# One branch for large counts of the early sums, expert weights by mask and product, keys and queries by thirds of the nodes

**Profile.** The page is one execution under the profiler, slowest core; times in us unless marked ns, Lnnn a source line. Parts: engine busy times, 40 slices in busy tenths (PEclk is TensorE's granted clock), DMA queues, the critical chain, the costliest instruction groups (busy, mean ns, idle before and its releaser), DMA issues.

```text
span 1111.8 us, 22526 instructions
## 1 busy us (share of the span) xinstructions
PE 1010.5 (91%) x7852; PEld 750.3 (67%) x7852; DVE 690.7 (62%) x1948; ACT 437.1 (39%) x1001; POOL 175.4 (16%) x322
## 2 busy tenths in 40 slices
PE   3999999979888889798799859999999999999997
PEld 1444556656666666588678559955877778777775
DVE  7899834199999999992032323313666567566653
ACT  4433521123444444454121213323554545545452
POOL 2000000023545555453010100000000000000000
PEclk9999999999999999899899969999999999999999
DMA  4600010000000000200000062310000000000000
GB/s 139 149 1 1 1 58 1 11 11 11 11 9 9 9 9 9 76 12 2 4 1 2 1 152 47 70 23 1 1 10 9 9 0 9 9 9 9 9 0 19
DMA packets 24208, 25.73 MB, mean 23 GB/s; under 512 B 11109, under 2 KB 15461, under 8 KB 24143
## 3 DMA queue, kind: packets, MB, share of 16 engines
q1 hardware_dynamic: 24142, 24.82, 8.5%
HBM read 18.41 MB, written 2.56 MB: 19 GB/s over the span
## 4 chain that ended last, share of the span: by engine, by line
PE 74%; DVE 14%; ACT 5%; issue 4%; DMA 1%; DVEq 1%; POOL 0%; SPq 0%; ACTq 0%; POOLq 0%
PE ps L1644 14%; PE ps L1637 14%; PE ps L1916 7%; PE ps L1901 6%; PE ps L1657 4%; PE ps L1876 4%; PE ps L1535 3%; PE ps L1546 3%; PE ps L1714 3%; PE ps L1500 3%; PE ps L1877 3%; DVE nmax L1433 3%; PE ps L1607 2%; ACT adj L996 2%; PE ps L1509 2%
## 5 line engine op out<-in xcount | busy, mean ns | idle before, releaser
L996 ACT ACTIVATE adj<-ps,nmax 125x226 f32<-125x226 f32 (+3 forms) x160 | 123.5, 776 | 143.8 <-DVE nmax L1433 74.8
L1433 DVE TENSOR_REDUCE nmax<-ps 125x1 f32<-125x1250 f32 x80 | 115.6, 1445 | 34.9 <-PE ps L1877 33.9
L1901 PEld LDWEIGHTS ps<-ident,adj 125*125 125x125 f32 x800 | 119.5, 189 | 17.4 <-issue 0.5
L1901 PE MATMUL ps<-ident,adj 125*125 125x125 f32 x800 | 128.9, 276 | 0.7 <-DVE regB L1449 0.3
L1637 PE MATMUL ps<-wD,colB 128*125 128x512 f32 x200 | 91.3, 599 | 6.1 <-ACT regB L1011 4.4
L1876 PE MATMUL ps<-adj,regA 128*125 128x512 f16 (+2 forms) x240 | 86.2, 360 | 2.7 <-ACT adj L996 2.6
L1877 PE MATMUL ps<-adj,regA 128*125 128x512 f16 (+2 forms) x240 | 81.7, 341 | 0.0
L734 POOL COPY adj<-rinv 125x512 f32<-125x512 f32 x10 | 6.1, 613 | 453.6 <-DVE rinv L1471 453.6
L1637 PEld LDWEIGHTS ps<-wD,colB 128*125 128x125 f32 x200 | 36.3, 189 | 49.3 <-issue 43.2
L1273 DVE FIND_INDEX8 i<-v,work 125x8 uint32<-125x256 f32 x160 | 63.9, 416 | 0.0
L1271 DVE MAX8 v<-work 125x8 f32<-125x256 f32 x160 | 55.9, 411 | 12.6 <-ACT work L852 12.6
(11 more groups left out here) (243 smaller groups left out, 2133.1 us busy)
## 6 DMA issues: line engine op xcount, KB each, us to landing
xres<-in_x SPq DMA_DIRECT2D x10, 250.0 KB
adj<-adj SPq DMA_DIRECT2D x8, 312.5 KB, 6.0
out_x<-adj SPq DMA_DIRECT2D x10, 250.0 KB
regA<-in_x SPq DMA_DIRECT2D x1, 2000.0 KB
regA<-adj SPq DMA_DIRECT2D x4, 312.5 KB, 4.1
wA<-in_Wl0T SPq DMA_DIRECT2D x1, 1024.0 KB, 13.5
wB<-in_Wr0T SPq DMA_DIRECT2D x1, 1024.0 KB, 6.1
wC<-in_Wl1T SPq DMA_DIRECT2D x1, 1024.0 KB, 22.0
```

Source lines behind the costliest of these rows:

```text
L996: nc.scalar.activation(probs[h % 2][:, lo:hi], psScore(h % 2)[:, lo:hi], ACT.Exp, bias=nmax[0:ROWS, h:h + 1], accum_out=psum_p[0:ROWS, i, ...
L1433: nc.vector.tensor_reduce(nmax[0:ROWS, h:h + 1], psScore(h % 2), X, ALU.max, negate=True).then_inc(a_max, 1)
L1901: last = tr(psTP[bank][:, ROWS * (k - lo):ROWS * (k - lo + 1)], probs[h % 2][:, ROWS * k:ROWS * (k + 1)], idr)
```

**Timings so far.**

| of the profiled execution | |
|---|---|
| its own time | 1113.84 us |
| span | 1111.8 us |
| mean granted TensorE clock | 0.975 |
| busy: PE / PEld / DVE / ACT / POOL | 1010.5 / 750.3 / 690.7 / 437.1 / 175.4 us |
| window 360 to 395 us (expert pipeline): PE / DVE / ACT / POOL busy | 32.13 / 33.85 / 18.53 / 16.29 us of 35 |
| window 640 to 660 us: PE busy, granted clock | 7.32 us of 20, 0.50 |
| keys (first to last product) | 655.7 to 693.4 us |
| queries (first to last product) | 693.5 to 729.1 us |

**Task.**

```
x = x + sage(N(x))       # two mean-of-neighbours convolutions, 21250 edges, relu
x = x + peer(N(x))       # product-key experts:
    q       = z @ w_q * c
    sim     = q . keys                       # 2 x 8 heads x 256 keys
    v0,i0   = top_k(sim[0],16); v1,i1 = top_k(sim[1],16)
    scores,idx = top_k(v0[:,None] + i0[None,:], 16)      # of 16 x 16 cells
    h       = gelu(q . weight_down[idx]) * softmax(scores)
    out     = h @ weight_up[idx]
h = N(x); x = x + relu((h + sum_of_neighbours(h)) @ W1 + b1) @ W2 + b2
h = N(x)                 # the router picks one of three attention weight sets
k = h @ wk; q = h @ wq; v = h @ wv           # 8 heads of 64
x = x + softmax(q k^T / 8) v @ wo
```

**Patch.** It has three parts. The cells that were chosen used to be marked with -3.0e38 and turned into weights by one VectorE operation (is less or equal, times). Now they are marked with -1.5 * 2^125, ScalarE makes a 0-or-1 mask of them (relu of scale and bias) and GpSimd multiplies it with the exponentials; the order of work on ScalarE, GpSimd and TensorE within a step changes with it (the queries' eviction comes first on ScalarE, the product `back` stands before `sage_sum` on TensorE, `coefficients` runs one step earlier). The low-half terms of the first seven neighbour sums stand in one branch in place of seven. Keys and queries are made in units of 128 outputs by 417 (or 416) nodes with four banks, the first four units going through the weights piece by piece as these arrive.

```diff
-REPLACED = -3.0e38
-TAKEN = -1.0e38
+REPLACED = -1.5 * 2.0 ** 125
+MASK_SCALE = -(2.0 ** -125)
...
+THIRDS = [(0, 417), (417, 834), (834, NODES)]
+UNITS = len(THIRDS) * FC
...
-        psKQ = [cols(1), cols(3)]
+        KQ_BANKS = (1, 2, 3, 4)
...
+        def unit(u):
+
+            lo, hi = THIRDS[u // FC]
+            return ps[:, KQ_BANKS[u % FC], 0:hi - lo], u % FC, slice(lo, hi)
...
-                                         ).then_inc(arrived, 16)
+                                         ).then_inc(arrived[f], 16)
                     repeated(wA, "wk", wk_in)
...
-            for part in range(2):
-                n = TILES // 2 * (part + 1)
-                at = slice(NODES // 2 * part, NODES // 2 * (part + 1))
-                sp.wait_ge(k_high, n + FREE)
-                sp.wait_ge(k_low, n + FREE)
+            for n, (lo, hi) in enumerate(THIRDS):
+                at = slice(lo, hi)
+                sp.wait_ge(k_high, FC * (n + 1) + FREE)
+                sp.wait_ge(k_low, FC * (n + 1) + FREE)
                 for k in (key_h, key_l):
                     kk = k.rearrange("p (c e) n -> p e c n", e=2)
                     sp.dma_start(kk[64:128, 0, :, at], kk[0:64, 0, :, at]).then_inc(k_crossed, 16)
                     sp.dma_start(kk[0:64, 1, :, at], kk[64:128, 1, :, at]).then_inc(k_crossed, 16)
...
+            def chosen(t, k):
+
+                hs = slice(4 * k, 4 * k + 4)
+                g.wait_ge(p_mask, 2 * t + k + 1)
+                g.wait_ge(p_exp, 2 * t + k + 1 + FREE)
+                nc.gpsimd.tensor_tensor(left[0:ROWS, hs, :], left[0:ROWS, hs, :], grid[0:ROWS, hs, :], ALU.mult
+                                        ).then_inc(p_weight, 1)
...
@@ -698,24 +712,26 @@
                 if there(t - 2):
                     pair_scores(t - 2, 0)
                     pair_scores(t - 2, 1)
-                if there(t - 3):
-                    coefficients(t - 3)
-                if there(t - 2):
                     gelu_end(t - 2)
                     shift(t - 2)
+                    chosen(t - 2, 0)
                 if there(t - 1):
                     gelu_tile(t - 1)
+                if there(t - 2):
+                    chosen(t - 2, 1)
                 if there(t - 3):
                     residual2(t - 3)
-                if there(t - 1):
-                    gelu_half(t - 1)
                 if there(t - 2):
                     lower_rows(t - 2, 0)
                     lower_rows(t - 2, 1)
+                if there(t - 1):
+                    gelu_half(t - 1)
                 if there(t - 3):
                     norm_scale(t - 3, ln3_act, ln3_pool)
                 if there(t):
                     inv_std(2 * t, x1_dve, 3 * t + 3, x1_rstd, 0)
+                if there(t - 2):
+                    coefficients(t - 2)
                 if there(t - 3):
                     norm_low(t - 3, xA, ln3_act, ln3_done)
 
...
+            def mask(t, k):
+
+                hs = slice(4 * k, 4 * k + 4)
+                act.wait_ge(p_pick, picked(t, 3, k))
+                nc.scalar.activation(left[0:ROWS, hs, :], left[0:ROWS, hs, :], ACT.Relu, scale=MASK_SCALE,
+                                     bias=nhalf[0:ROWS, 0:1]).then_inc(p_mask, 1)
...
@@ -897,31 +920,37 @@
                 nc.scalar.copy(ups[0:ROWS, :], psUp).then_inc(b_upS, 1)
 
             def peer_step(t):
+                if there(t - 1):
+                    queries_S(t - 1)
                 if there(t - 2):
                     exps(t - 2, 0)
-                if there(t - 1):
-                    queries_S(t - 1)
                 if there(t):
                     rows_T(t)
+                if there(t - 1):
+                    sims(t - 1, 0)
                 if there(t - 2):
                     exps(t - 2, 1)
                 if there(t - 1):
-                    sims(t - 1, 0)
                     hidden(t - 1)
+                if there(t - 2):
+                    mask(t - 2, 0)
+                if there(t - 1):
                     sims(t - 1, 1)
+                if there(t - 2):
+                    mask(t - 2, 1)
+                    chosen_exps(t - 2)
+                if there(t - 1):
+                    tanh(t - 1)
                 if there(t - 3):
                     up_S(t - 3)
-                if there(t - 1):
-                    tanh(t - 1)
                 if there(t - 2):
-                    chosen_exps(t - 2)
                     diagonals(t - 2)
                 if there(t - 3):
                     norm_high(t - 3, xs, xA, ln3_act, ln3_pool, ln3_done)
+                if there(t - 2):
+                    weights_S(t - 2)
                 if there(t):
                     front(t)
-                if there(t - 2):
-                    weights_S(t - 2)
 
             all_steps(act, peer_step)
 
...
-            for t in range(TILES):
-                at = slice(t * ROWS, (t + 1) * ROWS)
-                o = psKQ[t % 2]
-                act.wait_ge(k_k, t + 1)
-                nc.scalar.copy(kk[0:64, 0, :, at], o[0:64, :, :])
-                nc.scalar.copy(kk[64:128, 1, :, at], o[64:128, :, :]).then_inc(k_high, 1)
-            for t in range(TILES):
-                at = slice(t * ROWS, (t + 1) * ROWS)
-                o = psKQ[t % 2]
-                act.wait_ge(k_q, t + 1)
-                nc.scalar.mul(qq[0:64, 0, :, at], o[0:64, :, :], DHEAD ** -0.5)
-                nc.scalar.mul(cross[64:128, :, at], o[64:128, :, :], DHEAD ** -0.5).then_inc(q_high, 1)
+            for u in range(UNITS):
+                o, c, at = unit(u)
+                act.wait_ge(k_k, u + 1)
+                nc.scalar.copy(kk[0:64, 0, c, at], o[0:64, :])
+                nc.scalar.copy(kk[64:128, 1, c, at], o[64:128, :]).then_inc(k_high, 1)
...
-            def chosen(t, k):
-
-                hs = slice(4 * k, 4 * k + 4)
-                v.wait_ge(p_pick, picked(t, 3, k))
-                v.wait_ge(p_exp, 2 * t + k + 1 + FREE)
-                nc.vector.scalar_tensor_tensor(left[0:ROWS, hs, :], left[0:ROWS, hs, :], TAKEN, grid[0:ROWS, hs, :],
-                                               ALU.is_le, ALU.mult).then_inc(p_weight, 1)
...
@@ -1330,13 +1349,9 @@
                             top_index(t - 1, 0)
                         elif n == 9:
                             top_index(t - 1, 1)
-                    if there(t - 2) and n == 0:
-                        chosen(t - 2, 0)
                     if there(t) and n == 1:
                         mean_T2(t)
                     if there(t - 2) and n == 2:
-                        chosen(t - 2, 1)
-                    if there(t - 2) and n == 3:
                         inv_sums(t - 2)
...
-            for t in range(TILES):
-                at = slice(t * ROWS, (t + 1) * ROWS)
-                o = psKQ[t % 2]
-                v.wait_ge(k_high, t + 1 + FREE)
-                nc.vector.tensor_tensor(kl[0:64, 0, :, at], o[0:64, :, :], kk[0:64, 0, :, at], ALU.subtract)
-                nc.vector.tensor_tensor(kl[64:128, 1, :, at], o[64:128, :, :], kk[64:128, 1, :, at], ALU.subtract
+            for u in range(UNITS):
+                o, c, at = unit(u)
+                v.wait_ge(k_high, u + 1 + FREE)
+                nc.vector.tensor_tensor(kl[0:64, 0, c, at], o[0:64, :], kk[0:64, 0, c, at], ALU.subtract)
+                nc.vector.tensor_tensor(kl[64:128, 1, c, at], o[64:128, :], kk[64:128, 1, c, at], ALU.subtract
                                         ).then_inc(k_low, 1)
...
+            def gin_large(tiles):
+
+                with pe.If(large == 1):
+                    pe.wait_ge(ln3_done, TILES + FREE)
+                    for t in tiles:
+                        for f in range(FC):
+                            for k in range(TILES):
+                                for i in range(2):
+                                    sum_term(t, f, k, i, adj_l)
+
             def gin_end(t):
 
                 for f in range(FC):
-                    sum_term(t, f, TILES - 1, 0, adj_h)
-                with pe.If(large == 1):
-                    for f in range(FC):
-                        for k in range(TILES):
-                            for i in range(2):
-                                sum_term(t, f, k, i, adj_l)
-                for f in range(FC):
-                    last = sum_term(t, f, TILES - 1, 1, adj_h, stop=f == FC - 1)
+                    for i in range(2):
+                        last = sum_term(t, f, TILES - 1, i, adj_h, stop=f == FC - 1 and i == 1)
                 last.then_inc(n_agg, 1)
 
             def to_rows(o, lhs, w, start=True, stop=True):
@@ -1759,16 +1776,17 @@
                         gin_part(n, (8,))
                     pe.wait_ge(b_upS, TILES + FREE)
                     gin_part(6, range(9))
+                    gin_large(range(EARLY))
                 if there(t):
                     sage_dense(t)
+                if there(t - 2):
+                    back(t - 2)
                 if more:
                     sage_sum(t + 1)
```

(115 more changed lines are left out.)

**Outcome.** The kernel now needs 2.5% less time.

The changed kernel takes 1083.51 us (median of four runs, 1081.42 to 1084.39) beside 1111.32 us for the kernel before on the same chip: ratio 0.9747, 95% interval 0.9716 to 0.9777, or 27.8 us less. The profiled execution took 1084.06 us, its span is 1082.2 us, and the mean granted TensorE clock is 0.983 (0.975 before).

A forecast was written before the change was run, and what follows sets the result against it. The prediction took VectorE to set the expert pipeline's pace, with TensorE waiting for it. Savings of 14 us there, 5 from the branches and 6 from keys and queries sum to 25 us, so about 1086 us, range 1076 to 1100.

The forecast's parts named there:

- VectorE sets the pace of the expert pipeline and TensorE waits once a step: Expert pipeline: VectorE, busy 33.85 of 35 us, sets the step; TensorE, busy 32.13, waits for it once a step.
- Fourteen microseconds, all from the two operations, the new order giving only the room: Expert pipeline: two 857 ns VectorE operations leave each tile, 17 us over ten; 14 us counted, as filling and draining gain less.
- Mask and product about 1.1 us each: Expert pipeline: substitutes on ScalarE and GpSimd for VectorE's weight operations, about 1.1 us each by a product of similar size.
- The strongest way to lose: `back`, ahead of the neighbour sum, stalls TensorE by 3 us a step: Expert pipeline: `back` waits for a longer chain, TensorE stalls some 3 us every step, about 1116 us; slower given 0.03.
- The branches, 5 us: Neighbour sums: one branch takes most of 6.3 us lost without visible wait, and some low-clock time behind: 5 us.
- Keys and queries: 4 us from wider products, 2 us from an earlier start: Keys and queries: 33.6 us a matrix instead of 35.7, 4 us in all; starting on the first weight piece, about 2 us.

**Why the prediction held, and where its terms were off.**

The forecast was 1086 us within 1076 to 1100, from 14 us in the expert pipeline, 5 us from the branches and 6 us from keys and queries. Measured were 1083.51 us, ratio 0.9747 (0.9716 to 0.9777), so 27.8 us less. The main cause, and the largest single part, is that VectorE, whose work sets the length of a pipeline step, lost two operations of 857 ns a tile. With this alone the kernel went from 1110.64 to 1100.51 us and the step from 28.7 to 27.4 us; with the two operations put back into the changed kernel it took 1093.57 us instead of 1083.51.

- *VectorE sets the pace of the expert pipeline and TensorE waits once a step.* Right on the pace. From 290 to 430 us VectorE waited for neither TensorE nor ScalarE in the kernel before, while TensorE waited 2.9 us a step, in two waits and not one. The profile's chain before does run through TensorE and ScalarE, but where it crosses to VectorE, TensorE's sum lay ready for 2 us. The saving is smaller than the work: 1.3 to 1.4 us of step for 1.7 us. The operations overlap those behind them by about 0.1 us in the records, and with the old order VectorE then waited 0.14 us a step for ScalarE.
- *Fourteen microseconds, all from the two operations, the new order giving only the room.* This term was mis-sized in its parts. The room was there without the new order, as the 10.1 us with only the weights moved show. The pipeline did get shorter by 14.1 us from its first to its last dense product (254.9 to 240.8), but only 9.4 to 9.9 us of it belong to the weights; 4.2 to 4.7 us come from the new order, which the prediction counted as nothing. With the old order restored the kernel took 1087.26 us. That the total of 14 came out is luck: the term for the operations was too large by about what the missing term for the order came to.
- *Mask and product about 1.1 us each.* They take 749 and 1343 ns. Together they are 2.1 us in place of 0.86, for which no wait of VectorE or TensorE shows from 290 to 430 us in the changed kernel. At the last tile nothing covers it: from VectorE's last operation on the cells to the start of `back` it was 509.65 - 506.57 = 3.1 us in the kernel before and is 492.94 - 487.30 = 5.6 us now. `back` starts then as GpSimd's lower rows end, and no longer as ScalarE's diagonals do.
- *The strongest way to lose: `back`, ahead of the neighbour sum, stalls TensorE by 3 us a step.* In the changed kernel no such wait shows in the running pipeline. With VectorE's operations put back it showed, 11.9 us in seven waits, and cost no step time, because VectorE did not wait for TensorE.
- *The branches, 5 us.* The right mechanism and size: 6.2 us by the medians of the run with every branch back (1089.69 us), 4.7 us by its trace in the stretch where they stand. The visible waits fell from 6.3 to 2.7 us, and the clock fell less: on average it stood at 0.76 of full speed from 530 to 550 us before, behind the first of these waits, and at 0.91 from 510 to 530 us after, where the one wait left is. What costs is the jump over a long body. With ten branches of one matmul each the kernel took 1078.05 us, less than with one branch over 560 matmuls and three over eighty. The Trainium skill, "Runtime: NRT & Kernel Launch", section "Instruction fetch mechanics", says that a taken branch whose target lies outside the two pages of code at hand has to wait for a fetch. The traces agree as far as they go. With ten long bodies three of the jumps are followed by a wait of TensorE for nothing that the profile shows (2.3, 1.1 and 2.9 us before), with ten short ones none is. And the page of the profile counts 43 packets on the queue for instructions with ten long bodies, 40 with the four of the changed kernel and 37 with ten short ones, all else as in the changed kernel. That the waits are fetches is not shown directly.
- *Keys and queries: 4 us from wider products, 2 us from an earlier start.* The products gave 4.2 us (33.6 us was forecast for a matrix; from the first query product, 664.7 us, to the first value product, 698.3, it is 33.6). The start was sized too small: 3.7 us less of waiting, 10.5 to 6.8 us. With keys and queries made in tiles of 125 nodes again the kernel took 1089.68 us, 6.2 more.

The parts undone one at a time (weights, order, branches, keys and queries) give 10.1 + 3.8 + 6.2 + 6.2 = 26.3 us of the 27.8; the executions behind each median spread by 1 to 6 us.

**What to carry to other kernels.**

When two engines are each busy for nine tenths of a pipeline step, look at which of them waits for the other. Here TensorE waited 2.9 us a step and VectorE never for TensorE, so VectorE set the step, although the listed chain spent most of it on TensorE. Where a chain crosses engines at a sequencer's wait, check whether the engine itself was still busy; here it was, for 2 us. An operation taken off the engine that sets the step is worth nearly its time (1.3 to 1.4 us for 1.7 here). A slower substitute on engines with room (2.1 us for 0.86 here) cost no visible wait in the steady state and was paid once, at the last tile. A branch whose body is never run can cost by the code it jumps over, so gather such bodies in one place or keep them short, and look for the wait without a cause and the lowered clock behind it.

**What was not expected of the hardware.**

- A jump over eighty matmuls is followed by up to 2.9 us in which TensorE does nothing, and the clock follows: with three such waits from 513 to 526 us TensorE was granted 0.83 of 2.4 GHz on average from 510 to 530 us (part of the stretch at 1.2 GHz), with one 0.91, with none 1.00. Ten branches over single matmuls showed no pause at all.
- The 1.4 us that the two traces show given back in attention stay unexplained. From the first value to the last output product the traces of all the kernels here range from 375.8 to 378.2 us.
- The first key products of the changed kernel take up to 1034 ns where 512 is the median, since the clock is low after the router's wait (0.50 of full speed, or 1.2 GHz, from 628.9 to 631 us); starting earlier did not avoid that.
